# Attention by pairs of key tiles: two tiles of scores, then the preceding pair's products and denominators in one run

## What was changed

`main_steps` goes by pairs of tiles. Both tiles' scores come first, then the products of the preceding pair, then all sums that are due within it, then its denominators. In `all_steps`, after a narrow step (`pv`, `sum`, `den`) a following narrow step of the same stream is taken at once if it is ready within 0.6 us by the scheduler's clock, ahead of everything else. No step is added or dropped.

```diff
--- before.py
+++ after.py
@@ -700,6 +700,10 @@
 QUAD = 4
 SUM_LAG = 2
 
+PAIR = 2
+
+NARROW = ("pv", "sum", "den")
+
 ROWS_LAG = 7
 
 ONES_ROWS = 2
@@ -780,22 +784,24 @@
 
 def main_steps():
 
-    tiles = [(hg, g, t) for hg, g in UNITS for t in tiles_of(g)]
+    pairs = [(hg, g, t) for hg, g in UNITS for t in tiles_of(g) if t % PAIR == 0]
     out = []
-    for n in range(len(tiles) + 1):
-        if n < len(tiles):
-            hg, g, t = tiles[n]
-            out += [("st", hg, g, t, h) for h in range(HG)]
-            out += [("add", hg, g, t) for some in sum_groups(g) if t in some[1:]]
+    for n in range(len(pairs) + 1):
+        if n < len(pairs):
+            hg, g, first = pairs[n]
+            for t in range(first, first + PAIR):
+                out += [("st", hg, g, t, h) for h in range(HG)]
+                out += [("add", hg, g, t) for some in sum_groups(g) if t in some[1:]]
         if n > 0:
-            hg, g, t = tiles[n - 1]
-            out.append(("pv", hg, g, t))
-            last = t == tiles_of(g)[-1]
+            hg, g, first = pairs[n - 1]
+            some_tiles = range(first, first + PAIR)
+            out += [("pv", hg, g, t) for t in some_tiles]
+            end = some_tiles[-1]
+            last = end == tiles_of(g)[-1]
             lag = SUM_LAG if adder(hg, g) == "gpsimd" else 1
-            out += [("sum", hg, g, some[0]) for some in sum_groups(g) if some[-1] + lag == t
-                    or (last and some[-1] + lag > t)]
-            if not any(t in some for some in sum_groups(g)):
-                out.append(("den", hg, g, t))
+            out += [("sum", hg, g, some[0]) for some in sum_groups(g) if some[-1] + lag in some_tiles
+                    or (last and some[-1] + lag > end)]
+            out += [("den", hg, g, t) for t in some_tiles if not any(t in some for some in sum_groups(g))]
             if last:
                 out.append(("take", hg, g))
                 for first, end in pieces_of(hg):
@@ -1191,7 +1197,7 @@
 
 
 LOAD_AT, BESIDE_AT, BESIDE_PACE = (KG - 1, "qkv", 0, 1), (KG - 1, "turn_qk", 0), 0.7
-LEAD, PACE, SLACK = 64, 1.02, 0.1
+LEAD, PACE, SLACK, TOGETHER = 64, 1.02, 0.1, 0.6
 
 
 class Clock:
@@ -1424,6 +1430,10 @@
         if not streams["top"]:
             wish = ["main", "early"] + finals
         now = clock.now["pe"]
+        if out and out[-1][0] in NARROW and streams["main"] and streams["main"][0][0] in NARROW \
+                and ready["main"] <= now + TOGETHER:
+            emit("main")
+            continue
         able = [n for n in wish if n in ready and ready[n] <= now + SLACK]
         emit(able[0] if able else min(ready, key=lambda n: ready[n]))
     return out
```

## The computation

```python
def reference(x, ...):          # x: (4, 2048, 512), 16 heads of 32
    x = x + 0.5 * ffn(layernorm(x))
    x = x + attn(layernorm(x))
    x = x + 0.5 * ffn(layernorm(x))
    return x

def attn(x, Wqkv, bqkv, Wproj, bproj):
    q, k, v = split(x @ Wqkv.T + bqkv)       # per head
    q = q * rope + rotate(q) * (1 - rope)
    k = k * rope + rotate(k) * (1 - rope)
    att = q @ k.T / sqrt(32)
    att = softmax(where(causal, att, -inf))
    return (att @ v) @ Wproj.T + bproj

def ffn(x, ...):                 # M = 64 units of 16 hidden values each
    h = relu((x @ Win + bin_)[..., None] * W1 + b1)
    return (sum(h * W2, -1) + b2) @ Wout + bout
```

## The kernel as it stood

| | before |
|---|---|
| time, median of 3 (lowest, highest) | 732.7 us (730.57, 733.33) |
| profiled execution: its span | 731.9 us (slowest of 8 cores; 713.7 to 731.9) |
| TensorE (PE) busy | 620.9 us, 85% |
| VectorE (DVE) busy | 473.3 us, 65% |
| ScalarE (ACT) busy | 295.8 us, 40% |
| GpSimd (POOL) busy | 261.5 us, 36% |
| chain that ended last | PE 62%, DVE 15%, DMA 10%, ACT 7% |
| granted TensorE clock, slowest core | 0.903 |

### One profiled run, no edit

One profiled execution on the slowest core, in us unless ns is written; L12 is line 12 of the kernel. 1 busy time (PEld: TensorE's weight loads), 2 busy tenths in 40 slices (PEclk: granted clock), 3 DMA queues, 4 the chain that ended last, 5 costly groups with the idle time before them and its releaser, 6 DMA issues.

```text
span 731.9 us, 9456 instructions; the slowest of 8 cores (713.7 to 731.9 us)
## 1 busy us (share of the span) xinstructions
PE 620.9 (85%) x3600; PEld 370.9 (51%) x3600; DVE 473.3 (65%) x864; ACT 295.8 (40%) x621; POOL 261.5 (36%) x117
## 2 busy tenths in 40 slices
PE   2679898988869839998999889998978988999685
PEld 1336666677658514544445444454433544465453
DVE  4866976564535727798567576776777582955662
ACT  2443243120200204254545355454634365545654
POOL 0342410615246502128741347515366355500000
PEclk9979999999988657877789999999999999999799
DMA  8711353352591899500002940019500042000002
GB/s 212 229 46 41 91 155 115 99 175 57 168 187 52 187 208 191 116 1 14 1 1 47 203 97 1 0 21 206 121 0 1 1 131 86 1 1 1 0 30 86
DMA packets 55772, 61.89 MB, mean 85 GB/s; under 512 B 4144, under 2 KB 39216, under 8 KB 55728
## 3 DMA queue, kind: packets, MB, share of 16 engines
q1 hardware_dynamic: 55728, 61.30, 33.7%
HBM read 38.74 MB, written 22.54 MB: 84 GB/s over the span
## 4 chain that ended last, share of the span: by engine, by line
PE 62%; DVE 15%; DMA 10%; ACT 7%; SPq 3%; issue 2%; POOL 1%; ACTq 0%; POOLq 0%; DVEq 0%
PE ps L437 12%; PE ps L998 10%; PE ps L1028 9%; PE ps L1049 8%; DMA s_q<-q_t 6%; PE ps L1065 4%; DVE s_neg_parts L1139 4%; DVE s_chunk_max L1121 3%; PE ps L1576 3%; SPq L896 3%; PE ps L1010 2%; PE ps L1032 2%; PE ps L425 2%; DVE s_y_den L1147 2%; DMA f_x_sb<-in_x 2%
## 5 line engine op out<-in xcount | busy, mean ns | idle before, releaser
L1121 DVE TENSOR_REDUCE s_chunk_max<-ps 128x1 f32<-128x512 f32 (+1 forms) x320 | 193.5, 638 | 105.4 <-PE ps L998 64.6
L1103 ACT ACTIVATE s_probs<-ps 128x512 f32<-128x512 f32 (+3 forms) x384 | 168.6, 494 | 178.4 <-PE ps L1032 117.5
L998 PE MATMUL ps<-s_k,s_q 96*128 96x512 f32 (+1 forms) x320 | 139.6, 481 | 43.2 <-DVE s_chunk_max L1121 21.6
L1028 PE MATMUL ps<-s_q,s_k 98*128 98x512 f32 (+3 forms) x384 | 140.7, 416 | 4.8 <-ACT s_probs L1103 4.4
L437 PE MATMUL ps<-f_w_mm,f_xt 128*128 128x512 f32 x480 | 120.7, 406 | 3.5 <-DVE f_xt L584 3.5
L998 PEld LDWEIGHTS ps<-s_k,s_q 96*128 96x128 f32 x320 | 66.0, 217 | 102.2 <-DVE s_chunk_max L1121 52.1
L969 POOL TENSOR_TENSOR s_sums<-s_probs 128x2048 f32<-128x2048 f32 (+1 forms) x20 | 83.3, 4170 | 77.3 <-ACT s_probs L1103 77.3
L352 POOL TENSOR_TENSOR f_products<-f_qkv,f_rope 128x512 f32<-128x512 f32 x48 | 60.5, 1290 | 127.3 <-DVE f_qkv L614 124.1
L437 PEld LDWEIGHTS ps<-f_w_mm,f_xt 128*128 128x128 f32 x480 | 91.9, 195 | 25.0 <-DVE f_xt L584 5.1
L1028 PEld LDWEIGHTS ps<-s_q,s_k 98*128 98x128 f32 x384 | 78.5, 210 | 38.2 <-ACT s_probs L1103 20.3
L1049 PE MATMUL ps<-s_probs,s_v 128*32 128x512 f32 (+3 forms) x768 | 88.6, 535 | 2.7 <-ACT s_probs L1103 2.7
(11 more groups left out here) (102 smaller groups left out, 729.7 us busy)
## 6 DMA issues: line engine op xcount, KB each, us to landing
s_k<-k_t SPq DMA_DIRECT2D x24, 512.0 KB, 13.3
k_t<-f_qk_parts SPq DMA_DIRECT2D x32, 256.0 KB, 3.5
s_q<-q_t SPq DMA_DIRECT2D x24, 256.0 KB, 15.4
q_t<-f_qk_parts SPq DMA_DIRECT2D x16, 256.0 KB, 3.4
v_all<-f_qkv SPq DMA_DIRECT2D x4, 1024.0 KB, 5.8
s_v<-v_all SPq DMA_DIRECT2D x8, 512.0 KB, 15.9
f_x_sb<-in_x SPq DMA_DIRECT2D x3, 1024.0 KB, 7.4
f_qkv<-in_w_qkv SPq DMA_DIRECT2D x4, 768.0 KB, 13.4
```

Of the source, the lines that this page charges most:

```text
L998: mm = pe.matmul(bank[:, 0:width], q_sb[a][0:3 * DH, h, row:row + P], k_sb[a][0:3 * DH, h, GTOK * c:GTOK * c + width], start=True, stop=no ...
L1028: mm = pe.matmul(out[:, c0:GTOK], k_sb[a][:, h, P * t:P * t + P], q_sb[a][:, h, GTOK * g + c0:GTOK * g + GTOK], start=True, stop=not diagonal)
L1103: act.activation(probs[:, tile % PROB_SLOTS, h, c0:GTOK], ps[:, ST_BANKS[n % len(ST_BANKS)], c0:GTOK], ACT.Exp)\
L1121: dve.tensor_reduce(chunk_max[:, row_slot[hg, g, h], r, c:c + 1], ps[:, M_BANKS[n % len(M_BANKS)], 0:chunk_width(g, r, c)], AX_X, ALU.max)\
```

## Measured

Change in run time: +1.8%.

| | before | after |
|---|---|---|
| time, median of 4 (lowest, highest) | 733.0 us (730.6, 734.3) | 747.1 us (744.8, 748.0) |
| ratio | 1 | 1.018, 95% interval 1.013 to 1.022 |
| profiled execution, slowest core | 731.9 us | 744.5 us |
| median of its 8 cores | 723.2 us | 739.5 us |

The account below looks back on a forecast made before the run. It took TensorE to bound attention between 300 and 620 us. 733 - 8 (saved turns on the path) + 1 (longer narrow runs, later loads) = 726 us; it predicted 725 us, range 714 to 738.

Parts of the forecast that it names:

- The turns between wide and narrow matmuls: TensorE in attention: about 58 turns between wide and narrow matmuls saved at 0.17 us each, or 10 us.
- About four fifths of it lies on the path: Of the 10 us of turns saved on TensorE in attention, about four fifths shorten the time, which gives 8 us.
- Nothing is added but narrow runs of up to four sets ...; I take 1 us back: Attention: narrow runs up to 3.7 us, with three banks each for DVE and ACT, and later head-group loads cost 1 us.
- The strongest way to the other side: Attention: long narrow runs starve DVE, waits for maxima banks double from 16.6 us, time about 740 us; chance of slower 0.16.

## Review

### Why the prediction was wrong

**The main cause.** The changed kernel took 747.1 us where 725 were forecast and 733.0 stood before, 1.8% slower (1.3 to 2.2%). The loss has two parts. Attention has eight units, each ending with the reciprocals of its denominators; they are timed from TensorE's restart after its wait for q, near 267 us. In the first two units the paired order took 132.6 us from that restart, where the order tile by tile took 119.0 (medians of eight cores). And the merge of the streams moved steps of the last stage: putting those back alone, with the pairs kept, brought the stretch from the seventh unit's end to the program's end from 116.3 to 109.6 us, and moving them alone, without pairs, made it 121.0 from 112.9. With both undone (first two units tile by tile, last stage in its old places, pairs in the other 72 tiles) the kernel ran at 0.984 (0.976 to 0.993) of the time before. So pairs as such gain; where they were applied and what they displaced lost more.

**The turns between wide and narrow matmuls: right in kind.** The forecast had 58 turns saved at 0.17 us each. Runs of narrow matmuls fell from 107 to 47, and two tiles' products took 0.87 us each in one run. With GpSimd's additions cut short in both kernels, the sixth unit ran at full clock and without a stop of over 0.5 us, and pairs saved 3.8 us there with 10 runs fewer. Of that, 1.4 us were short waits for ACT and DVE, which leaves 0.24 us a run, so the term was if anything too small. The Trainium skill's TensorEngine Tiling (Array Packing), Key Properties, says that changing the tiling mode drains TensorE; the trace before agrees in kind, with 0.32 us where 0.23 us is usual on the way in and 0.97 us for 0.89 on the way out.

**"About four fifths of it lies on the path": wrong.** The forecast read this share from TensorE's idle time. Its window from 300 to 620 us is idle for 29.5 of 320 us, 9%, which says nothing of how the clock answers, and it begins some 32 us after the restart, so most of the first unit lay outside it. Between the second and the seventh unit's end, 221.1 us became 222.6: none of the gain of 56 tiles shows. The same order of TensorE's steps took 218.3 us there in the profile with the last stage put back, so a gain of 3 us may be hidden in the scatter, and with pairs from the third unit on it was 5.0 us (216.1). What took the rest is the granted clock, as far as the traces show; no run held it fixed. In windows of 1 us, the time at full speed that the clock withheld there rose from 10.2 to 22.1 us (18.6 us with the last stage put back, 15.4 us with pairs from the third unit on). An estimate: 34 narrow runs fewer in this stretch at 0.24 us are 8 us, and the clock withheld 5 to 12 us more. On one core TensorE paused there four times for over 2.5 us in either kernel; behind the pauses it ran at 1.2 GHz for about 3 us at a time before, and for about 7 to 10 us after. The Trainium skill, TensorE: Matmul & The Clock Gate, What's actually happening, says that the default state is throttled and activity releases it; the traces agree, with the granted clock at 0.77 in the 30 us around a pause of 3.55 us in the second unit, where it was 0.92 and 0.96 in the two halves of the same 30 us before, around a pause of 2.31 us.

**"Nothing is added but narrow runs of up to four sets ...; I take 1 us back": the term that failed most.** In its place the first two units lost 13.6 us. Three things show in them:
- DVE's small operations on the negated maxima can take 4.0 to 4.4 us while GpSimd adds, in both kernels. When the additions were cut, the longest subtraction fell from 4.35 to 1.12 us (the median is 0.15 us in both), and the loss in the first two units was 6.3 us, not 13.6. Tile by tile, a narrow run stood in one such hold and took 1.06 us of it; by pairs none did, and the pause grew from 2.31 to 3.55 us. The Trainium skill, SBUF — State Buffer, Who interferes with whom, says that a DVE instruction with two SBUF inputs contends with a GpSimd instruction that reads SBUF; the trace agrees for the subtraction (two inputs, 4.06 us beside an addition of GpSimd).
- At the start, the first products stand behind 16 score matmuls and 44 of the maxima, where 8 and 39 stood before: they start 16.9 us after the restart and not 10.4.
- At the first unit's end TensorE then has almost nothing but maxima for about 15 us, paced by DVE. With the additions cut one core had a clock of 0.58 there against 0.89, although TensorE was busy for 14.69 of 15 us. That the wide spacing of these matmuls lowered the clock is argued, not shown; no run varied it by itself. This is the lesser part: with pairs but narrow runs not joined, TensorE had 68 matmuls in these 15 us where the changed kernel had 41 (medians of the cores), the clock was 0.91, and the first two units still took 129.2 us.

**The strongest way to the other side: near the mark, with the lesser half of the mechanism.** The forecast named long narrow runs that starve DVE, waits for maxima banks doubled from 16.6 us, and 740 us. The waits rose to 25.6 us on the slowest core (median of the eight cores from 18.8 to 25.8). But with the rule that joins narrow runs taken away and the pairs kept, the first two units still took 129.2 us, so joined runs make about 3 of the 13.6 us. The greater part, about 10 us, lies in the order of the scores. That 740 us came nearer to 747.1 than the forecast did is in part luck, as the measured time also holds the cost of the last stage.

**What was not looked at: the other streams.** The forecast gave the last stage no term. The order of all steps comes from one greedy merge. With pairs it placed three transposes and a norm of the last stage behind the last unit's reciprocals, and gave the steps behind them another order; on one core TensorE then waited 5.55 us for a DVE step of 0.42 us. Putting these steps back brought 6.7 us (116.3 to 109.6 from the seventh unit's end). The sum as written also gives 726 us, and 725 were forecast.

**What stays open.** The excess over 0.17 us per saved run (0.24 us by the sixth unit); why half clock lasted two to three times as long behind pauses of about the same length (a narrow run of two tiles stood within one such time, but no run isolates that); why the clock fell where the profile shows no idle time of TensorE; and what, beyond the late start of the first products (6.5 us), makes up the 10 us that the order of the scores costs in the first two units.

### What to carry to other kernels

Where one greedy merge orders several streams, a change to one reorders them all: compare the whole order, the stages that nobody meant to touch above all. A run of independent work on the bound engine also covers stalls of its neighbours. Gathering such runs saves their turns but can lengthen the pauses between (2.31 to 3.55 us here), and a pause costs more than its length where the clock falls behind it (7 to 10 us at half clock here). So try the gathering part by part: here it paid from the third unit on (0.984 of the time before), and not in the first two. That a lack of slack in DVE is what sets those two apart fits the traces, but no run shows it by itself.

### What the runs showed of the hardware

- Cutting GpSimd's additions to 32 columns took about 44 us off the median core of the kernel before (723.2 to 679.7 us), much more than the 21.6 us of pauses that the profile of its slowest core ascribes to DVE's reductions. Between the second and the seventh unit's end the time that the clock withheld fell from 10.2 to 0.0 us.
- A cast of 128x4 elements to fp32r with one SBUF input took long as well, up to 4.45 us beside an addition of GpSimd, while the reciprocals (128x128), 13 of 32 of them beside an addition, stayed between 0.887 and 0.953 us (the changed kernel, core 4):

```profile
L1141 DVE CAST s_neg_parts<-s_neg_max x32: 105/160/4445, 241.4 to 607.6; 128x4 fp32r<-128x4 f32 x32
...
L1153 DVE RECIPROCAL s_y_den<-s_y_den x32: 887/895/953, 325.4 to 684.8; 128x128 f32<-128x128 f32 x32
```

- TensorE can stand at half clock for most of a stretch without an idle gap in the profile: with pairs and the additions cut it was busy 14.69 of 15 us at a granted clock of 0.58, while DVE paced its matmuls.
